# A fused transformer block on 8 cores: the attention's weighing issued in quarters, and the gate's product with the first residual sum made on its own, one unit later

## The chip, the cores and the metric

One Trainium2 chip, 8 cores, one launch. Each core works on its own 4 of the 32 batch rows and exchanges nothing with the others. The metric is the device time in microseconds (us) of the slowest core; lower is better.

## The reference, cut to what matters

All in float32; a sequence has 128 tokens of 128 features, 16 heads of 8 features, a hidden width of 512.

```
x = rmsnorm(tokens) * (1 + 0.1 tanh(scale)) + shift            # FiLM
q, k, v = x @ qkv_w.T + qkv_b ; rotary on q and k
t1   = tokens + masked_attn(q, k, v) @ out_w.T + out_b         # attention 1 (self)
cq   = rmsnorm(t1) @ wq.T + bq ; ck, cv from rmsnorm(side)
upd  = (masked_attn(cq, ck, cv) @ mha_out_w.T + b) * valid     # attention 2 (cross)
gate = sigmoid([t1, upd] @ gate_w.T + gate_b)
t2   = t1 + gate * upd
g, val = rmsnorm(t2) @ gu_w.T + gu_b
out  = t2 + (silu(g) * val) @ down_w.T + down_b
```

The gate's product is a sum of two: t1 with one half of `gate_w`, upd with the other.

## The kernel before

**Units and bursts.** A core has 8 attention units: self-attention of its 4 rows (units 0 to 3), then cross-attention of the same rows (units 4 to 7). TensorE's work is written out by hand. `burst(k)` (L269) makes scores, two score banks of the unit that is started ("a", for the maxima) and two of the unit before it ("b", transposed, for the exponentials) at once, on separate tiles of the array. An odd burst makes the first two a banks of a unit (heads 0 to 7); an even burst makes the other two and the first two b banks of the unit before; the following odd burst makes that unit's last two b banks.

**What follows a burst.** VectorE takes the maximum of every a bank (`maxima`, L860, two a burst). ScalarE takes the exponential of every b bank (`exps`, L693, two a burst: quarters 0 and 1 of a unit after an even burst, 2 and 3 after an odd one; a quarter is 4 heads). TensorE then weighs: `weigh(n, r)` (L337) multiplies the exponentials with the values, half a unit (8 heads, two exps) a call. The stretch of TensorE's own work between an even burst and the next is here called the **short gap**, that after an odd burst the **long gap**.

- Short gap: `out_product(n)` (L358, the projection of self-attention row n), after burst 4 also the keys of the cross-attention ("ck", L463), after burst 6 its values ("cv", L465), after burst 8 a bias ("mob", L468). Nothing else after burst 10.
- Long gap: the maxima turned (`turn_tops`, L330), `weigh(n, 0)`, the root of unit n's mean square turned (`turn_root`, L372), `weigh(n, 1)`, and the cross query ("cq", L444).

**The loop and the tail.** Bursts 0 to 11 are in a loop (L426); bursts 12 to 16 and the gates, the two hidden halves (`hidden_units`, L390) and the `down` products are in an order written out by hand (L469 to L510).

**Engines in order.** Each engine takes its instructions in the order of the program. On VectorE an even burst's step is `divide(n)` (L865), the two maxima, and only then `keep_t1(n)` (L882), which reads out's bank and makes t1. On ScalarE an even burst's step is the two exps, the square of t1 (`square_2`), the copy of ck or cv (`keep_v`, L674) and the mean (`mean_of`); an odd one's is two exps and `keep_top` (L700), the copy of the turned maxima.

**Banks.** PSUM has 8 banks; two of them, G0 and G1, serve all the small products. `take` (L216) gives the one of the two that was taken longer ago and first waits until all readers of its last content are done:

```
k = min((G0, G1), key=lambda i: used[i]) if at is None else at
wait(pe, emptied[k], left[k])
```

So two products that ask without naming a bank get them in turn. In the loop of before, from burst 6 on, the takers are: out G1, cv G0 | mean square G1, tops G0, root G1, cq G0 | out G1, mob G0 | mean square G1, tops G0, root G1, cq G0 | out G1 | mean square G0, tops G1, root G0, cq G1 (bursts 6, 7, 8, 9, 10, 11). In the tail, banks are named.

**The gate.** Only in the tail: `gate_product(b)` (L382) multiplies t1 and, once ScalarE has made upd (`update`, L714), upd, into one bank (L384, L386); ScalarE's `gate_tanh` (L721) reads it; VectorE's `keep_t2` (L895) makes t2 in two steps. From t2 the chain goes by ScalarE (`square_3`), TensorE (`squares_3`), ScalarE (`mean_of`), GpSimd (`root_of`, L539), TensorE (`root_3`) and VectorE (`keep_norm3`) to the hidden products.

Of the kernel before, what the change touches and what calls it, by code (L numbers as in the profile page):

```python
# [67 lines left out]
def build(nc, x_tok, x_feat, side_tok, mask, tables, cols, w_early, w_mid, w_late, gu_rows, out):  # L68
    with ExitStack() as ctx:
# [6 lines left out]
        def bank(name):  # L76
# [44 lines left out]
        att = [sb(f"att{p}", [D, T]) for p in range(2)]  # L121
        t1, sq2, norm2, upd, gate_th, gated, t2, t2_bias, sq3, norm3, result = (sb(n, [D, T]) for n in (
            "t1", "sq2", "norm2", "upd", "gate_th", "gated", "t2", "t2_bias", "sq3", "norm3", "result"))
        hid = sb("hid", [D, NB, CH * S])
# [29 lines left out]
        inverse_set, quotient_set, att_set = sem("inverse_set"), sem("quotient_set"), sem("att_set")  # L154
        sq2_set, gated_set, t2_set, t2_bias_set, sq3_set, stored = (sem(n) for n in (
            "sq2_set", "gated_set", "t2_set", "t2_bias_set", "sq3_set", "stored"))
        filled = [sem(f"bank{k}_filled") for k in range(BANKS)]
# [54 lines left out]
        def _(pe):  # L212
# [123 lines left out]

            def weigh(n, r):  # L337

                ph, b = divmod(n, NB)
                u = n % 2  # L340
                if r == 0:
                    taken(pe, "v" if ph == SELF else "cv")
                    wait(pe, o_taken, n)
                pe.wait_ge(exp_done, NQ * n + 2 * (r + 1))
                for j in range(2):
                    for c in range(4):
                        h = 8 * r + 2 * c + j
# [7 lines left out]
                if r == 1:  # L355
                    mm.then_inc(pv_done, 1)

# [20 lines left out]
            def out_mo(b, at):  # L378
                pe.wait_ge(att_set, NB + b + 1)
                dense(("mo", b), wl[:, W_MO, :], att[CROSS][:, of(b)], 1, at)  # L380

            def gate_product(b, at):  # L382
                to, done = take(("gate", b), 1, at)
                pe.matmul(to[:, 0:S], wl[:, W_GATE, :], t1[:, of(b)], start=True, stop=False)  # L384
                taken(pe, ("mo", b))
                pe.matmul(to[:, 0:S], wl[:, W_GATE + 1, :], upd[:, of(b)], start=False, stop=True).then_inc(done, 1)  # L386

# [38 lines left out]
            for k in range(BURSTS - 5):  # L426
# [3 lines left out]
                if not even:  # L430
                    if k == 1:
                        pe.wait_ge(eye_set, 1)
                    turn_tops(half)
                    if k == 1:
                        rotated(3)
                    if n >= -1:
                        weigh(n + 1, 0)
                    if 0 <= n < NB:
                        turn_root(("r2", n), 2, n)
                    if n >= -1:  # L440
                        weigh(n + 1, 1)
                    if 0 <= n < NB:
                        taken(pe, ("r2", n))
                        dense(("cq", n), wm[:, W_CQ, :], norm2[:, of(n)])  # L444
                    if k == 3:
                        pe.wait_ge(s_normed, 1)
                        turn("side", s_n, 0, NB, 1)
                    continue
                n = (k - 4) // 2
                if 0 <= n < NB:  # L450
                    out_product(n)
                if k == 0:
                    pe.wait_ge(x_normed, PAIRS)
                    turn(("xm", 1), x_n, PB, PB, PB)
                    rotated(2)
# [13 lines left out]
            burst(12)  # L469
            out_mo(0, G0)  # L470
            gate_product(0, G1)
            burst(13)
            turn_tops(6, G0)
            weigh(5, 0)
            squares_3(0, G1)
            weigh(5, 1)
            burst(14)
            out_mo(1, G0)
            root_3(0, G1)
            pe.wait_ge(max_done, NQ * (UNITS - 1) + 2)  # L480
            gate_product(1, G2)
            hidden_units(0, 0, G1)
            burst(15)
            turn_tops(7, G0)
            weigh(6, 0)
            squares_3(1, G2)
            burst(16)
            weigh(6, 1)
            hidden_units(0, 1, G0)
            root_3(1, G2)  # L490
            weigh(7, 0)
            out_mo(2, B0)
            weigh(7, 1)
            gate_product(2, B1)
# [43 lines left out]
        def _(pool):  # L538
# [85 lines left out]
            for ph in range(2):  # L624
                heads = v_pad[ph][:, :, :].rearrange("t b (n c) -> t (b n) c", c=52)
                pool.memset(heads[:, :, 16:17], 1.0).then_inc(pads_set, 1)
                pool.memset(heads[:, :, 35:36], 1.0).then_inc(pads_set, 1)
            pool.wait_ge(pads_set, 5)
# [30 lines left out]
        def _(act):  # L659
# [54 lines left out]
            def update(b):  # L714
                src = full_in(act, ("mo", b))
                if b == 0:
                    act.wait_ge(bias_set, 1)
                act.activation(upd[:, of(b)], src[:, 0:S], ACT.Identity, bias=valid_mo_bias[:, b:b + 1],
                               scale=valid[:, b:b + 1]).then_inc(taken_sem(("mo", b)), 1)

            def gate_tanh(b):  # L721
                src = full_in(act, ("gate", b))
                act.activation(gate_th[:, of(b)], src[:, 0:S], ACT.Tanh, scale=0.5, bias=half_gate_b[:, :]
                               ).then_inc(taken_sem(("gate", b)), 1)

# [45 lines left out]
            for k in range(BURSTS - 5):  # L771
# [27 lines left out]
                if k == 6:  # L799
                    keep_v("cv", CROSS)  # L800
                if 0 <= n < NB:
                    mean_of(("ss2", n), 2, n)
            keep_cross_q(3)
            exps(5, 0)
            update(0)
            exps(5, 1)
            gate_tanh(0)
# [30 lines left out]
        def _(dve):  # L838
# [51 lines left out]
            def keep_norm2(b):  # L890
                src = full_in(dve, ("r2", b))
                dve.scalar_tensor_tensor(norm2[:, of(b)], t1[:, of(b)], col[:, C_SQW:C_SQW + 1], src[:, 0:S],
                                         ALU.mult, ALU.mult).then_inc(taken_sem(("r2", b)), 1)

            def keep_t2(b):  # L895
                taken(dve, ("gate", b))
                dve.scalar_tensor_tensor(gated[:, of(b)], gate_th[:, of(b)], 1.0, upd[:, of(b)],
                                         ALU.add, ALU.mult).then_inc(gated_set, 1)
                dve.wait_ge(gated_set, b + 1)
                dve.scalar_tensor_tensor(t2[:, of(b)], gated[:, of(b)], 0.5, t1[:, of(b)], ALU.mult, ALU.add  # L900
                                         ).then_inc(t2_set, 1)
# [87 lines left out]
            maxima(6, 2)  # L989
            maxima(6, 3)  # L990
            keep_t2(0)
            maxima(7, 0)
# [3 lines left out]
            maxima(7, 3)  # L996
            keep_norm3(0)
            keep_t2(1)
            hidden_1(0)
            divide(6)  # L1000
            keep_norm3(1)
            hidden_2(0)
            divide(7)
            keep_t2(2)
            hidden_1(1)
            keep_result(0)
            keep_t2(3)
            keep_norm3(2)
# [87 lines left out]
```

## Time and profile before

| | us |
|---|---|
| median of 2 runs (87.74 to 87.82) | 87.78 |
| the profiled execution | 88.51 |
| its span on the slowest core (core 2) | 86.7 |
| spans of the 8 cores | 84.9 to 86.7 |

Over the span TensorE's matmuls are busy 77.0 us (89%), its weight loads 59.4 (69%), VectorE 52.5 (61%), ScalarE 45.3 (52%), GpSimd 28.7 (33%); DMA has nearly ended by 18 us. Times in the rows below are microseconds from the start of the span. Matmuls are pipelined and their ends are modelled, so the distance between two starts says more of a matmul's price than its duration. On the critical chain of before, 66% is TensorE and 12% ScalarE.

### The profile page before, as it was taken

Reading aid. Unit: us, or ns where it says so; the run is one execution under the profiler, and the core shown is the slowest. Engines: PE = TensorE matmul, PEld = TensorE weight load, DVE = VectorE, ACT = ScalarE, POOL = GpSimd, SP = SyncE. Lnnn points to the kernel's source line nnn. Section 1 sums busy time; section 2 is a strip of 40 time slices with the busy share of each in tenths; the row PEclk is TensorE's granted clock in tenths of the full one; section 3 lists DMA queues with packets and bytes.
Section 4 is the critical chain, followed back from the end, with each engine's and each line's share of the span. In section 5 each row is a group of like instructions: output and inputs, shape, how many; then the busy total and the mean of one; then the engine's idle time right before and its main releaser. Section 6 shows DMA issues by size and latency. Waiting matters only on the chain.

```text
span 86.7 us, 2711 instructions; the slowest of 8 cores (84.9 to 86.7 us)
## 1 busy us (share of the span) xinstructions
PE 77.0 (89%) x1111; PEld 59.4 (69%) x1111; DVE 52.5 (61%) x132; ACT 45.3 (52%) x116; POOL 28.7 (33%) x63
## 2 busy tenths in 40 slices
PE   3925998799989999999999999798999999999970
PEld 1305596588958567867667567666786879889960
DVE  4510639899657577666866666676711667648340
ACT  2800556658778872872672673863728835521200
POOL 7940032846910224624623723704200300340000
PEclk9999999999999999999999999999999999999999
DMA  1545697600000000000000000000000000100111
GB/s 30 95 65 184 151 318 166 283 0 8 4 8 0 4 8 0 0 0 8 0 0 8 0 4 8 0 0 8 0 0 0 8 0 0 30 0 8 30 30 30
DMA packets 2484, 3.24 MB, mean 37 GB/s; under 512 B 412, under 2 KB 1820, under 8 KB 2472
## 3 DMA queue, kind: packets, MB, share of 16 engines
q1 hardware_dynamic: 2184, 2.99, 11.8%
q10 hardware_dynamic: 288, 0.08, 1.0%
q8 instruction: 9, 0.15, 0.6%
q14 instruction: 3, 0.02, 0.1%
HBM read 2.80 MB, written 0.26 MB: 35 GB/s over the span
## 4 chain that ended last, share of the span: by engine, by line
PE 66%; ACT 12%; DMA 7%; issue 5%; DVE 5%; SPq 0%; DVEq 0%
PE ps_a L319 10%; ACT probs L697 8%; DMA we<-w_early 7%; PE ps_o L349 6%; PE ps_b L325 5%; PE ps_g L256 5%; PE ps_g L399 4%; PE ps_g L319 4%; PE ps_g L267 4%; PE ps_a L301 3%; PE ps_g L413 3%; PE ps_b L399 2%; PE ps_g L262 2%; PE ps_b L311 2%; PE ps_g L247 2%
## 5 line engine op out<-in xcount | busy, mean ns | idle before, releaser
L697 ACT ACTIVATE probs<-ps_b 128x512 f32<-128x512 f32 x30 | 16.7, 595 | 12.3 <-PE ps_b L325 12.3
L325 PE MATMUL ps_b<-by_head,keys 32*128 32x128 f32 x240 | 17.7, 275 | 0.0
L862 DVE TENSOR_REDUCE top<-ps_a 128x4 f32<-128x512 f32 x21 | 13.8, 683 | 5.8 <-PE ps_a L319 3.2
L319 PE MATMUL ps_a<-keys,by_head 32*128 32x128 f32 x168 | 17.0, 275 | 0.0
L325 PEld LDWEIGHTS ps_b<-by_head,keys 32*128 32x128 f32 x240 | 16.2, 186 | 0.0
L319 PEld LDWEIGHTS ps_a<-keys,by_head 32*128 32x128 f32 x168 | 15.7, 186 | 0.2
L349 PE MATMUL ps_o<-probs,v_pad 128*32 128x128 f32 x256 | 10.3, 279 | 0.7 <-ACT probs L697 0.2
L541 POOL TENSOR_TENSOR rt<-ms,minus_half 128x1 f32<-128x1 f32 x8 | 4.4, 552 | 18.4 <-ACT ms L708 18.4
L319 PE MATMUL ps_g<-keys,by_head 32*128 32x128 f32 x72 | 10.1, 274 | 0.0
L319 PEld LDWEIGHTS ps_g<-keys,by_head 32*128 32x128 f32 x72 | 9.3, 187 | 0.0
L349 PEld LDWEIGHTS ps_o<-probs,v_pad 128*32 128x32 f32 x256 | 6.0, 109 | 2.9 <-ACT probs L697 1.8
L591 POOL TENSOR_TENSOR by_head<-cross_q,col 128x512 f32<-128x512 f32 x4 | 4.5, 1127 | 10.0 <-ACT cross_q L690 10.0
L862 DVE TENSOR_REDUCE top<-ps_g 128x4 f32<-128x512 f32 x9 | 6.2, 684 | 2.4 <-PE ps_a L319 2.4
L311 PE MATMUL ps_b<-top_t,ones_mask 32*128 32x512 bf16 x30 | 7.2, 385 | 0.4
L232 PE MATMUL ps_b<-warm 128*128 128x512 bf16 x13 | 5.7, 593 | 1.3 <-POOL warm L609 1.3
L256 PEld LDWEIGHTS ps_g<-xm,we 128*128 128x128 f32 x32 | 5.4, 260 | 1.6 <-issue 1.5
L256 PE MATMUL ps_g<-xm,we 128*128 128x128 f32 x32 | 5.9, 352 | 0.6 <-ACT xm L671 0.6
L301 PE MATMUL ps_a<-ones_mask,pick 32*128 32x512 bf16 x21 | 6.1, 383 | 0.4 <-ACT by_head L685 0.4
L870 DVE STREAM_TRANSPOSE turned<-ps_o 128x256 f32<-128x256 f32 x8 | 3.6, 450 | 4.4 <-PE ps_o L349 4.4
L703 ACT ACTIVATE top_t<-ps_g 128x512 bf16<-128x512 bf16 x8 | 4.8, 601 | 1.1 <-PE ps_g L334 1.1
L605 POOL CAST top_part<-top 128x16 bf16<-128x16 f32 x8 | 2.0, 255 | 9.1 <-DVE top L862 8.7
L545 POOL TENSOR_TENSOR rt<-ms,minus_half 128x2 f32<-128x2 f32 (+1 forms) x3 | 2.4, 813 | 7.7 <-ACT ms L741 6.7
(174 smaller groups left out, 161.9 us busy)
## 6 DMA issues: line engine op xcount, KB each, us to landing
wl<-w_late SPq DMA_DIRECT2D x1, 960.0 KB, 6.4
x_in<-x_tok SPq DMA_DIRECT2D x2, 128.0 KB, 2.4
we<-w_early SPq DMA_DIRECT2D x1, 256.0 KB, 5.3
s_in<-side_tok SPq DMA_DIRECT2D x1, 256.0 KB, 3.3
wm<-w_mid SPq DMA_DIRECT2D x1, 256.0 KB, 3.6
x_t<-x_feat SPq DMA_DIRECT2D x1, 256.0 KB, 3.9
out<-result SPq DMA_DIRECT2D x4, 64.0 KB, 1.5
we<-w_early SPq DMA_DIRECT2D x1, 128.0 KB, 6.3
```

What stands on the lines that cost most here:

```text
L232: pe.matmul(ps_b[k % 2][:, :], warm[:, 0:128], warm[:, :], start=True, stop=True)
L256: mm = pe.matmul(to[:, of(i)], we[:, w, :], xm[:, of(b)], start=True, stop=True)
L301: pe.matmul(bank_of_a(n, j)[:, :].rearrange("q (h k) -> q h k", h=HT), pick[rows, :], ones_mask[rows, of(b)].unsqueeze(1).to_broadcast([QU ...
L311: pe.matmul(bank_of_b(n, j)[:, :], ones_mask[rows, of(b)], top_t[rows, n % 2, :], start=True, stop=False)
L319: mm = pe.matmul(bank_of_a(n, j)[:, of(h)], by_head[ph][rows, b, h, :], keys[ph][rows, of(b)], start=False, stop=h == HT - 1)
L325: mm = pe.matmul(bank_of_b(n, j)[:, of(h)], keys[ph][rows, of(b)], by_head[ph][rows, b, h, :], start=False, stop=h == HT - 1)
L349: mm = pe.matmul(ps_o[32 * c:32 * c + 32, u * 256:(u + 1) * 256].rearrange("p (b r q) -> p r b q", r=2, q=32)[:, r], v_pad[ph][:, b, at:at ...
L399: mm = pe.matmul(to[:, of(j)], wl[:, at + j, :], norm3[:, of(b)], start=False, stop=j == CH - 1)
L591: pool.tensor_tensor(by_head[CROSS][:, b, :, :], cross_q[:, of(b)].unsqueeze(1).to_broadcast([D, HT, S]), col[:, C_HEAD:C_HEAD + HT].unsqu ...
L697: act.activation(probs[:, n % 2, j * HT * S:(j + 1) * HT * S], bank_of_b(n, j)[:, :], ACT.Exp, scale=SCALE).then_inc(exp_done, 1)
L703: act.activation(top_t[:, n % 2, :], src[:, :].bitcast(BF16)[:, 0:HT * S], ACT.Copy).then_inc(taken_sem(("top", n)), 1)
L862: dve.tensor_reduce(top[:, n, HT * j:HT * (j + 1)], bank_of_a(n, j)[:, :].rearrange("p (h k) -> p h k", h=HT), AX.X, ALU.max, negate=True) ...
```

## The change

1. `weigh(n, first, last)` takes quarters (4 heads, one exps) in place of halves, and each quarter waits for its own exps only. The order of heads in the output and the place of the constant-one columns in the padded values follow.
2. In the loop, quarter 0 of a unit moves from the long gap to the short gap before it, behind out_product. In the tail the quarters are spread in a similar way.
3. The gate's product with t1 becomes a product of its own, `gate_of_t1(b)`, with a bank of its own: for rows 0 to 2 in the short gap of the unit after, between out_product and the weighing; for row 3 in the tail. ScalarE copies it to SBUF (`keep_gate_t1`).
4. `gate_product` makes only the part of upd. VectorE adds the copy to it (`add_gate`), and ScalarE's tanh reads that sum from SBUF.

```diff
-            def weigh(n, r):
+            def weigh(n, first, last=None):
...
-                pe.wait_ge(exp_done, NQ * n + 2 * (r + 1))
...
+                for i in range(first, (first if last is None else last) + 1):
+                    if i == 0:
+                        taken(pe, "v" if ph == SELF else "cv")
+                        wait(pe, o_taken, n)
+                    pe.wait_ge(exp_done, NQ * n + i + 1)
...
+            def gate_of_t1(b, at=None):
+
+                if b == 0:
+                    pe.wait_ge(wl_s, 16)
+                to, done = take(("gate_t1", b), 1, at)
+                taken(pe, ("out", b))
+                pe.matmul(to[:, 0:S], wl[:, W_GATE, :], t1[:, of(b)], start=True, stop=True).then_inc(done, 1)
+
             def gate_product(b, at):
                 to, done = take(("gate", b), 1, at)
-                pe.matmul(to[:, 0:S], wl[:, W_GATE, :], t1[:, of(b)], start=True, stop=False)
                 taken(pe, ("mo", b))
-                pe.matmul(to[:, 0:S], wl[:, W_GATE + 1, :], upd[:, of(b)], start=False, stop=True).then_inc(done, 1)
+                pe.matmul(to[:, 0:S], wl[:, W_GATE + 1, :], upd[:, of(b)], start=True, stop=True).then_inc(done, 1)
...
                     if n >= -1:
-                        weigh(n + 1, 0)
+                        weigh(n + 1, 0 if n < 0 else 1, 1)
                     if 0 <= n < NB:
                         turn_root(("r2", n), 2, n)
                     if n >= -1:
-                        weigh(n + 1, 1)
+                        weigh(n + 1, 2, 3)
...
                 if 0 <= n < NB:
                     out_product(n)
+                    if n >= 1:
+                        gate_of_t1(n - 1)
+                    weigh(n + 1, 0)
...
             burst(12)
             out_mo(0, G0)
+            gate_of_t1(3, G1)
+            weigh(5, 0)
             gate_product(0, G1)
             burst(13)
             turn_tops(6, G0)
-            weigh(5, 0)
+            weigh(5, 1)
             squares_3(0, G1)
-            weigh(5, 1)
+            weigh(5, 2, 3)
             burst(14)
             out_mo(1, G0)
             root_3(0, G1)
+            weigh(6, 0)
             pe.wait_ge(max_done, NQ * (UNITS - 1) + 2)
             gate_product(1, G2)
             hidden_units(0, 0, G1)
+            weigh(6, 1)
             burst(15)
             turn_tops(7, G0)
-            weigh(6, 0)
             squares_3(1, G2)
+            weigh(6, 2)
             burst(16)
-            weigh(6, 1)
+            weigh(6, 3)
             hidden_units(0, 1, G0)
+            weigh(7, 0)
             root_3(1, G2)
-            weigh(7, 0)
+            weigh(7, 1, 2)
             out_mo(2, B0)
-            weigh(7, 1)
+            weigh(7, 3)
             gate_product(2, B1)
...
+            def keep_gate_t1(b):
+                src = full_in(act, ("gate_t1", b))
+                act.activation(gate_t1[:, of(b)], src[:, 0:S], ACT.Copy).then_inc(taken_sem(("gate_t1", b)), 1)
+
             def gate_tanh(b):
-                src = full_in(act, ("gate", b))
-                act.activation(gate_th[:, of(b)], src[:, 0:S], ACT.Tanh, scale=0.5, bias=half_gate_b[:, :]
-                               ).then_inc(taken_sem(("gate", b)), 1)
+                taken(act, ("gate", b))
+                act.activation(gate_th[:, of(b)], gate_in[:, of(b)], ACT.Tanh, scale=0.5, bias=half_gate_b[:, :]
+                               ).then_inc(gate_set, 1)
...
                 if k == 6:
                     keep_v("cv", CROSS)
+                if 1 <= n < NB:
+                    keep_gate_t1(n - 1)
                 if 0 <= n < NB:
                     mean_of(("ss2", n), 2, n)
             keep_cross_q(3)
             exps(5, 0)
             update(0)
+            keep_gate_t1(3)
             exps(5, 1)
             gate_tanh(0)
...
+            def add_gate(b):
+                src = full_in(dve, ("gate", b))
+                taken(dve, ("gate_t1", b))
+                dve.tensor_tensor(gate_in[:, of(b)], src[:, 0:S], gate_t1[:, of(b)], ALU.add
+                                  ).then_inc(taken_sem(("gate", b)), 1)
+
             def keep_t2(b):
-                taken(dve, ("gate", b))
+                dve.wait_ge(gate_set, b + 1)
...
             divide(7)
+            add_gate(2)
             keep_t2(2)
             hidden_1(1)
             keep_result(0)
+            add_gate(3)
             keep_t2(3)
```

`add_gate(0)` and `add_gate(1)` stand directly ahead of `keep_t2(0)` and `keep_t2(1)` in the same way.

## Rows read from the trace of the kernel before

**Rows 1.** The page: the span, and busy time by engine
```profile
span 86.7 us, 2711 instructions; the slowest of 8 cores (84.9 to 86.7 us)
PE 77.0 (89%) x1111; PEld 59.4 (69%) x1111; DVE 52.5 (61%) x132; ACT 45.3 (52%) x116; POOL 28.7 (33%) x63
```

**Rows 2.** Critical chain (start, us, what), short gap after burst 10
```profile
47.74 1.07 ACT probs L697 x2
48.86 0.37 PE ps_b L311
```

**Rows 3.** Timeline of TensorE, tail: start, us, operation, [idle before it]
```profile
69.50 0.65 PE L349 MATMUL ps_o<-probs,v_pad 128*32 128x128 f32 x16
70.08 0.49 PE L267 MATMUL ps_b<-att,wl 128*128 128x128 f32 x2
70.50 0.64 PE L349 MATMUL ps_o<-probs,v_pad 128*32 128x128 f32 x16
```

**Rows 4.** Timeline, burst 3's long gap: the second half weighed, the next product
```profile
25.42 0.65 PE L349 MATMUL ps_o<-probs,v_pad 128*32 128x128 f32 x16 [0.24 <-ACT probs L697]
26.00 0.66 PE L247 MATMUL ps_g<-eye,s_n 128*128 128x128 f32 x4
```

**Rows 5.** Timeline, short gap after burst 4: exps, ck, and burst 5
```profile
27.98 1.08 ACT L697 ACTIVATE probs<-ps_b 128x512 f32<-128x512 f32 x2 [0.39 <-PE ps_b L325]
28.13 1.02 PE L267 MATMUL ps_g<-side_t,wm 128*128 128x512 f32 x2
29.09 0.39 PE L301 MATMUL ps_a<-ones_mask,pick 32*128 32x512 bf16 x2
```

**Rows 6.** Timeline, after burst 6: cv, t1, burst 7, keep_v, mean square
```profile
34.73 1.06 PE L262 MATMUL ps_g<-wm,side_t 128*128 128x128 f32 x8
35.68 0.34 DVE L887 SCALAR_TENSOR_TENSOR t<-ps_g,out_bias,x_t 128x128 f32<-128x128 f32 x1
35.71 0.38 PE L301 MATMUL ps_a<-ones_mask,pick 32*128 32x512 bf16 x1
36.27 0.59 ACT L677 ACTIVATE v_pad<-ps_g 128x512 f32<-128x512 f32 x1
36.48 0.38 PE L370 MATMUL ps_g<-mean_col,sq 128*128 128x1 f32 x2
```

**Rows 7.** Timeline, after burst 8: mob, burst 9's b banks, t1
```profile
41.33 0.28 PE L366 MATMUL ps_g<-col,wl 128*128 128x1 f32 x2
41.82 0.86 PE L311 MATMUL ps_b<-top_t,ones_mask 32*128 32x512 bf16 x2
42.28 0.34 DVE L887 SCALAR_TENSOR_TENSOR t<-ps_g,out_bias,x_t 128x128 f32<-128x128 f32 x1
```

**Rows 8.** Timeline, end of burst 9's long gap: keep_top, cq
```profile
45.16 0.61 ACT L703 ACTIVATE top_t<-ps_g 128x512 bf16<-128x512 bf16 x1
45.91 0.48 PE L267 MATMUL ps_g<-norm,wm 128*128 128x128 f32 x2
```

**Rows 9.** Timeline of ScalarE: two activations of 128 columns
```profile
46.43 0.37 ACT L690 ACTIVATE cross_q<-ps_g,col 128x128 f32<-128x128 f32 x1 [0.66 <-PE ps_g L267]
57.60 0.30 ACT L728 ACTIVATE sq<-t 128x128 f32<-128x128 f32 x1
```

**Rows 10.** Timeline, tail: rows 2 and 3 from gate to root
```profile
72.54 0.25 DVE L897 SCALAR_TENSOR_TENSOR gated<-gate_th,upd 128x128 f32<-128x128 f32 x1
72.93 0.60 ACT L732 ACTIVATE hid<-ps_g 128x512 f32<-128x512 f32 x1 [0.74 <-PE ps_g L399]
74.23 0.28 DVE L922 SCALAR_TENSOR_TENSOR result<-ps_g,t_bias 128x128 f32<-128x128 f32 x1
74.54 0.37 ACT L723 ACTIVATE gate_th<-ps_a,half_gate_b 128x128 f32<-128x128 f32 x1 [0.47 <-PE ps_a L386]
75.13 0.55 POOL L541 TENSOR_TENSOR rt<-ms,minus_half 128x1 f32<-128x1 f32 x1 [7.16 <-ACT ms L708]
75.83 0.29 PE L376 MATMUL ps_b<-eye,rt 128*128 128x128 f32 x1
```

More of the change, by code:

```diff
@@ L121, in build @@
         att = [sb(f"att{p}", [D, T]) for p in range(2)]
-        t1, sq2, norm2, upd, gate_th, gated, t2, t2_bias, sq3, norm3, result = (sb(n, [D, T]) for n in (
-            "t1", "sq2", "norm2", "upd", "gate_th", "gated", "t2", "t2_bias", "sq3", "norm3", "result"))
+        t1, sq2, norm2, upd, gate_t1, gate_in, gate_th, gated, t2, t2_bias, sq3, norm3, result = (sb(n, [D, T]) for n in (
+            "t1", "sq2", "norm2", "upd", "gate_t1", "gate_in", "gate_th", "gated", "t2", "t2_bias", "sq3", "norm3", "result"))
         hid = sb("hid", [D, NB, CH * S])
@@ L154, in build @@
         inverse_set, quotient_set, att_set = sem("inverse_set"), sem("quotient_set"), sem("att_set")
-        sq2_set, gated_set, t2_set, t2_bias_set, sq3_set, stored = (sem(n) for n in (
-            "sq2_set", "gated_set", "t2_set", "t2_bias_set", "sq3_set", "stored"))
+        sq2_set, gate_set, gated_set, t2_set, t2_bias_set, sq3_set, stored = (sem(n) for n in (
+            "sq2_set", "gate_set", "gated_set", "t2_set", "t2_bias_set", "sq3_set", "stored"))
         filled = [sem(f"bank{k}_filled") for k in range(BANKS)]
@@ L335, in turn_tops @@
                 mm.then_inc(done, 1)
-            def weigh(n, r):
+            def weigh(n, first, last=None):
                 ph, b = divmod(n, NB)
                 u = n % 2
-                if r == 0:
-                    taken(pe, "v" if ph == SELF else "cv")
-                    wait(pe, o_taken, n)
-                pe.wait_ge(exp_done, NQ * n + 2 * (r + 1))
-                for j in range(2):
-                    for c in range(4):
-                        h = 8 * r + 2 * c + j
+                for i in range(first, (first if last is None else last) + 1):
[3 more added lines that the diff above has]
+                    pe.wait_ge(exp_done, NQ * n + i + 1)
+                    r, j = divmod(i, 2)
+                    for c in range(HT):
+                        h = HT * i + c
                         at = 26 * h - 8 * j
@@ L354, in weigh @@
                             start=(j == 0), stop=(j == 1))
-                if r == 1:
-                    mm.then_inc(pv_done, 1)
+                    if i == NQ - 1:
+                        mm.then_inc(pv_done, 1)
             def out_product(b):
@@ L624, in _ @@
             for ph in range(2):
-                heads = v_pad[ph][:, :, :].rearrange("t b (n c) -> t (b n) c", c=52)
-                pool.memset(heads[:, :, 16:17], 1.0).then_inc(pads_set, 1)
-                pool.memset(heads[:, :, 35:36], 1.0).then_inc(pads_set, 1)
+                heads = v_pad[ph][:, :, :].rearrange("t b (r j c w) -> t (b r) j c w", j=2, c=HT, w=26)
+                pool.memset(heads[:, :, 0, :, 16:17], 1.0).then_inc(pads_set, 1)
+                pool.memset(heads[:, :, 1, :, 9:10], 1.0).then_inc(pads_set, 1)
             pool.wait_ge(pads_set, 5)
@@ L990, in _ @@
             maxima(6, 3)
+            add_gate(0)
             keep_t2(0)
@@ L997, in _ @@
             keep_norm3(0)
+            add_gate(1)
             keep_t2(1)
@@ L1054 @@
     down_w = list(given["down_w"].reshape(D, CH, D).transpose(1, 0, 2))
-    kept = np.arange(D).reshape(2, 4, 2, HD).transpose(1, 0, 2, 3).reshape(-1)
+    kept = np.arange(D).reshape(2, 2, 4, HD).transpose(2, 0, 1, 3).reshape(-1)
     shared = {
```

## The prediction, as it was put on record before the change was run

> **What bounds the kernel now.** I read the page first: TensorE is busy for 89% of the span [rows 1]. That alone does not say which wait ends last, so next comes the critical chain. In the loop it alternates between TensorE and ScalarE: after a burst the two exps follow, 1.07 us, and only then the second b bank of the next burst begins [rows 2]. A gap of TensorE thus has a floor of about 1.1 us, and TensorE's own work in it is free up to there and costs its full price beyond. The timelines then show which gaps are full. The short gap after burst 10 has free room, that after burst 8 some. Those after bursts 4 and 6 have none: ck ends just as burst 5 begins, when the exps (to 29.06) are done as well [rows 5], and cv fills TensorE until burst 7 [rows 6]. The change puts more work into these gaps, and takes it from long gaps that wait for exps at their end. So the question is what each gap's last wait is, and, as the two shared banks are handed out in turn, whose reader the new order waits for.
>
> **Price of a quarter.** A half from start to next start is 70.08 - 69.50 = 0.58 us [rows 3], so a quarter is 0.29. A full product after weighing takes 70.50 - 70.08 = 0.42 [rows 3], which includes a weight load that nothing hides; I take 0.1 for each product that starts after TensorE has stood still (bounds 0 and 0.2), for cv and mob, 0.2 in all.
>
> **Long gap after burst 3: -0.25.** Only the fourth quarter has to wait for the last exps; the third goes into the 0.24 of idle ahead of the second half [rows 4]. The next product starts about 0.25 earlier. Nothing else is due there later than that.
>
> **Short gap after burst 4: +0.71.** weigh(1, 0) waits for the first exps, 27.98 + 0.54 = 28.52 (half the pair) [rows 5]. It starts at 28.55 and ends at 28.84; behind it is queued ck, which takes 29.09 - 28.13 = 0.96 [rows 5]. Burst 5 begins at 29.80 in place of 29.09.
>
> **Short gap after burst 6: +1.32.** Here the bank decides. The takers of the two banks are now out G1, gate_of_t1 G0, cv G1, so cv must wait for out's reader. That is `keep_t1`, behind both maxima on VectorE: it runs from 35.68 to 36.02 [rows 6]. cv, before at 34.73, starts at about 36.05, and takes 0.98 as before [rows 6]. gate_of_t1 (at most the 0.42 of a product after weighing [rows 3]) and the quarter (0.29) would end at 34.73 + 0.42 + 0.29 = 35.44, fit within this wait and cost nothing; without it they would cost 0.7 by themselves.
>
> **In burst 7: +0.20.** The mean square now asks for G0, which ScalarE's `keep_gate_t1` must have read, and that stands behind `keep_v` of cv. Burst 7 begins at 37.03 on the old clock, and its mean square is due 36.48 - 35.71 = 0.77 later, at 37.80 [rows 6]. keep_v runs from 37.08 for 0.59 [rows 6] and the copy for 0.37 [rows 9], overlapping a little: read at about 37.95. Bounds: 0 and 0.4. The nearest rows for the copy are 0.37 (from PSUM, with a bias column) and 0.30 (from SBUF, without) [rows 9]; it reads PSUM, so I take 0.37. Both rows agree with the price that follows to 0.02. The Trainium skill, "ScalarE: Activation LUTs", section on what ACT_TABLE_LOAD costs, prices an activation with immediate scale and bias at 186 ns + 0.833 ns an element, 0.29 us here, as only column operands add 93 ns each; a Copy has none, and by that price the sum would be 0.07 us lower in each of the two places where a copy is on the path, 90.5 in place of 90.7.
>
> **Short gap after burst 8: +0.57.** The same turn of the banks: out G0, gate_of_t1 G1, mob G0. mob, before at 41.33, waits for t1, which ends at 42.62 [rows 7]. It starts at 42.65 and with about 0.2 (two matmuls that together take 0.28, ends overlapping [rows 7]) ends at 42.86. The second b bank began at 41.82 + 0.86 - 0.39 = 42.29 [rows 7]. After burst 10 there is no third product: the quarter starts when the first exps end, 47.74 + 0.54 = 48.28, and ends at 48.57, before the 48.86 at which burst 11 gets its second b bank [rows 2]: 0. The cover is the second exps; without it gate_of_t1 and the quarter would show, 0.7.
>
> **Long gaps after bursts 5, 7, 9, 11: -0.10 each, -0.40.** A quarter less would be -0.29, but cq takes the bank of the turned maxima, and so waits for `keep_top`, 45.16 + 0.61 = 45.77 [rows 8]. cq can start at 45.81, not 45.62, against 45.91 before. What is late next is this read. Bounds: -0.29 and 0.
>
> **Tail: +0.55.** Moved quarters: the one ahead of burst 15 costs 0.29, and the copy ahead of exps(5, 1) delays burst 13 by about 0.25; both come back where halves have become quarters (after burst 13 and after burst 16), so by the second hidden half of row 0 I take 0. The matmuls of t1 and gate saved for rows 2 and 3 fill time that TensorE then waits for upd. What stays is the new chain gate, add, tanh. For row 2, VectorE's `gated` started at 72.54 straight after divide(7) [rows 10]; now the add goes there, 0.28 by the nearest VectorE operation that reads 128 columns of PSUM [rows 10], and the tanh, 0.37, can only start at 72.92. Behind this tanh on ScalarE are queued the hidden tanh of row 1 (72.93, now 73.20) and the update of row 3; behind `gated` on VectorE, hidden_1(1), the result of row 0 (74.23, now 74.53), and then the add of row 3, 74.78 to 75.06. So row 3's tanh goes from 74.54 to about 75.1, and with it the mean of row 2 queued behind it, GpSimd's root (75.13) and its turn (75.83) [rows 10], for which the hidden products wait; from there to the end TensorE has no slack. Bounds: 0 (if something else is later there) and 0.9 (if row 3's tail is late once more).
>
> Edits that cost nothing: the constant columns (the same count of memsets, long before they are read), the order of weights (made before launch), and the extra reads in SBUF.
>
> **Sum.** -0.25 + 0.71 + 1.32 + 0.20 + 0.57 - 0.40 + 0.55 + 0.20 = +2.90 us. Against the profiled execution, 88.51 with a span of 86.7 and 1.8 around it, that makes a span of 89.6 and 91.4; the median of the runs is 0.73 below the profiled execution, so 87.78 + 2.90 = 90.7.
>
> **Rivals.**
> - *The shared banks are always free in time* (not slower). If cv, mob and cq never waited for a reader, cv would start when the quarter ends, 35.44, for +0.71, burst 8's gap and burst 7 would cost nothing, and each long gap would give the whole 0.29: -0.25 + 0.71 + 0.71 - 1.16 = 0.0 with a covered tail, 87.8; a tail that gains two products, 0.4, gives 87.4. It decides whether VectorE has read out by 35.44; the row says 36.02, and `take` has no other choice, so only an earlier `keep_t1` helps, which the change does not make. Chance 0.09, nearly half of it for over 2% faster.
> - *A covered tail and whole quarters*: 2.90 - 0.55 - 0.76 = 1.6, 89.4. For it: the order of the tail leaves TensorE waiting at the root of row 2 in any case, and a small shift of keep_top frees cq. Against: the waits of rows 8. Chance 0.14.
> - *Every new start from rest costs its weight load*: four quarters behind waits and three products at 0.2, and the tail at 0.9, make +3.8 to +4, 91.7. Chance 0.07.
> - The forecast as worked out, 89.6 to 91.5 with its bounds: chance 0.70.
>
> **Numbers.** 2% is about what a measurement here can tell from no change, 86.0 to 89.5. Slower by over 2%: nearly all of the forecast, the third rival and a third of the second, 0.80; within: 0.16; faster: 0.04. The range goes from 89.0 (second rival with its own play) to 91.5.
>
> **What would show it.** Right: TensorE idle before cv (L262) and before mob, released by VectorE's t1; ck behind the quarter, burst 5 some 0.7 later than its exps; cq about 0.1 earlier within its gap, straight after keep_top; in the tail a tanh of row 3 released by the add, and the root of row 2 half a microsecond later against burst 12. Wrong: cv that starts before t1 is made, long gaps shorter by 0.3, a root of row 2 as early as before; then the sum falls to 1 or less.

## The result, and the profile after

The changed kernel is slower: 93.1 us median (92.26 to 94.46, 11 runs) against 88.24 for the kernel before beside it, ratio 1.0535 with a 95% interval of 1.0481 to 1.0589. The forecast was slower, 90.7 with a range of 89.0 to 91.5: direction and place were right, the size was not. The ratio leaves out executions over 1.5% slower than the fastest of the same kernel; of the changed kernel these had a clock of 0.945 to 0.963 on one or two single cores, the profiled one (core 3 below) among them.

The page of the changed kernel's slowest core, its spans of two cores, and shares of the critical chain:

```profile
span 92.0 us, 2730 instructions; the slowest of 8 cores (89.1 to 92.0 us)
PE 78.8 (86%) x1111; PEld 58.6 (64%) x1111; DVE 53.8 (58%) x136; ACT 46.2 (50%) x120; POOL 28.4 (31%) x63
PEclk9997599999999999999999999999996699999999
PE 59%; DVE 12%; ACT 11%; DMA 7%; issue 7%; POOL 1%; SPq 0%; DVEq 0%
...
core 2: 90.4 us, clock 1.000
core 3: 92.0 us, clock 0.963
```

Against [rows 1], TensorE has as many matmuls and a smaller share; on the chain VectorE stands at 12% (5% on the page of before). The 66 in the clock line is core 3 alone and comes last below. All other readings in this section are from core 2, at full clock, as in [rows 2 to 10].

The gaps, from the timeline of core 2 (start, us, operation, idle before it and what ended it). After burst 4, which answers to [rows 5]:

```profile
27.18 1.09 ACT L714 ACTIVATE probs<-ps_b 128x512 f32<-128x512 f32 x2 [0.18 <-PE ps_b L325]
27.92 0.43 PE L351 MATMUL ps_o<-probs,v_pad 128*32 128x128 f32 x8 [0.44 <-ACT probs L714]
28.27 1.13 PE L267 MATMUL ps_g<-side_t,wm 128*128 128x512 f32 x2
29.33 0.39 PE L301 MATMUL ps_a<-ones_mask,pick 32*128 32x512 bf16 x2
```

TensorE stands still until the first exps is done, then come the quarter (0.35 to the next start) and ck (1.06). After burst 6, against [rows 6]:

```profile
35.87 0.34 DVE L911 SCALAR_TENSOR_TENSOR t<-ps_g,out_bias,x_t 128x128 f32<-128x128 f32 x1
36.27 1.16 PE L262 MATMUL ps_g<-wm,side_t 128*128 128x128 f32 x8 [0.35 <-DVE t L911]
37.97 0.27 ACT L740 ACTIVATE gate_t<-ps_g 128x128 f32<-128x128 f32 x1
38.38 0.35 PE L372 MATMUL ps_g<-mean_col,sq 128*128 128x1 f32 x2 [0.18 <-ACT gate_t L740]
```

cv starts when VectorE has read out's bank, and within burst 7 the mean square starts when ScalarE has read the gate's product with its copy: the two bank waits of the prediction, named by the trace. After burst 8 [rows 7], and at the end of burst 9's long gap [rows 8]:

```profile
44.12 0.34 DVE L911 SCALAR_TENSOR_TENSOR t<-ps_g,out_bias,x_t 128x128 f32<-128x128 f32 x1
44.60 0.35 PE L368 MATMUL ps_g<-col,wl 128*128 128x1 f32 x2 [0.44 <-DVE t L911]
44.90 0.39 PE L311 MATMUL ps_b<-top_t,ones_mask 32*128 32x512 bf16 x2
47.77 0.60 ACT L720 ACTIVATE top_t<-ps_g 128x512 bf16<-128x512 bf16 x1
48.52 0.46 PE L267 MATMUL ps_g<-norm,wm 128*128 128x128 f32 x2 [0.15 <-ACT top_t L720]
```

The tail, against [rows 10]: the add, the tanh that waits for it (1.55 of idle), row 3's tanh, and the root of row 2 for which TensorE now waits; above them the quarter ahead of burst 15, and TensorE's wait for row 2's upd:

```profile
65.94 0.43 PE L351 MATMUL ps_o<-probs,v_pad 128*32 128x128 f32 x8
66.30 0.39 PE L311 MATMUL ps_b<-top_t,ones_mask 32*128 32x512 bf16 x2
...
74.53 0.46 PE L395 MATMUL ps_b<-upd,wl 128*128 128x128 f32 x2 [0.28 <-ACT upd L735]
75.65 0.25 DVE L922 TENSOR_TENSOR gate_in<-ps_b,gate_t 128x128 f32<-128x128 f32 x1
75.94 0.40 ACT L744 ACTIVATE gate_th<-gate_in,half_gate_b 128x128 f32<-128x128 f32 x1 [1.55 <-DVE gate_in L922]
78.14 0.40 ACT L744 ACTIVATE gate_th<-gate_in,half_gate_b 128x128 f32<-128x128 f32 x1 [0.77 <-DVE gate_in L922]
78.77 0.55 POOL L558 TENSOR_TENSOR rt<-ms,minus_half 128x1 f32<-128x1 f32 x1 [7.75 <-ACT ms L725]
79.46 0.29 PE L378 MATMUL ps_b<-eye,rt 128*128 128x128 f32 x1 [0.44 <-POOL rt L558]
```

**Where the time went.** On every core whose clock is full from burst 0 on, the same stretch has the same length in every profile, to about 0.02 us, so kernels can be compared stretch by stretch. A stretch runs from the start of a burst's last score bank to that of the next; "end" is the start of the last `down` product (83.30 in before, 86.94 in the changed kernel). Worked out from the starts in the timelines of TensorE (us, core 2 of both):

| stretch | before | changed | difference | forecast |
|---|---|---|---|---|
| burst 3 to 4 | 3.59 | 3.38 | -0.21 | -0.25 |
| 4 to 5 (ck) | 2.53 | 3.56 | +1.03 | +0.71 |
| 5 to 6 | 4.04 | 4.02 | -0.02 | -0.10 |
| 6 to 7 (cv) | 2.56 | 4.00 | +1.44 | +1.42 |
| 7 to 8 | 4.04 | 4.24 | +0.20 | +0.10 |
| 8 to 9 (mob) | 2.53 | 3.29 | +0.76 | +0.67 |
| 9 to 12 | 10.61 | 10.57 | -0.04 | -0.20 |
| 12 to 14 | 6.13 | 6.21 | +0.08 | 0 |
| 14 to 15 | 4.23 | 4.63 | +0.40 | 0 |
| 15 to 16 | 3.14 | 3.14 | 0 | 0 |
| 16 to end | 16.90 | 17.49 | +0.59 | +0.55 |
| burst 0 to end | 68.79 | 73.02 | +4.23 | +2.90 |

(The forecast's 0.2 for weight loads stands with cv and mob.) The medians differ by 4.9, the ratio makes 4.7 us at 88: 0.5 to 0.6 is not in this table. Nor is the time before burst 0, which differs from core to core (12.7 to 14.5 us in the profile of before, 12.7 to 14.3 in that of the changed kernel) and has a part in which core is the slowest.

### The profile page after: what moved, and what is told of

It is laid out like the page before. It is cut to its first block, busy times and chain, and to the rows that moved or that the text cites. A ratio compares the mean times of both kernels' runs of the same rounds, so it can differ in the third digit from the quotient of the medians.

```text
span 92.0 us, 2730 instructions; the slowest of 8 cores (89.1 to 92.0 us)
## 1 busy us (share of the span) xinstructions
PE 78.8 (86%) x1111; PEld 58.6 (64%) x1111; DVE 53.8 (58%) x136; ACT 46.2 (50%) x120; POOL 28.4 (31%) x63
## 4 chain that ended last, share of the span: by engine, by line
PE 59%; DVE 12%; ACT 11%; DMA 7%; issue 7%; POOL 1%; SPq 0%; DVEq 0%
PE ps_a L319 9%; DMA we<-w_early 7%; PE ps_o L351 6%; PE ps_b L325 5%; ACT probs L714 5%; PE ps_g L256 5%; DVE top L886 4%; PE ps_g L319 4%; PE ps_a L301 3%; PE ps_g L267 3%; PE ps_g L262 2%; PE ps_g L372 2%; PE ps_g L422 2%; PE ps_b L408 2%; ACT top_t L720 2%
## 5 line engine op out<-in xcount | busy, mean ns | idle before, releaser
L325 PE MATMUL ps_b<-by_head,keys 32*128 32x128 f32 x240 | 18.3, 284 | 0.0
L325 PEld LDWEIGHTS ps_b<-by_head,keys 32*128 32x128 f32 x240 | 17.0, 195 | 0.0
L351 PE MATMUL ps_o<-probs,v_pad 128*32 128x128 f32 x256 | 12.8, 287 | 1.3 <-ACT probs L714 1.3
L351 PEld LDWEIGHTS ps_o<-probs,v_pad 128*32 128x32 f32 x256 | 5.4, 109 | 5.3 <-issue 2.5
L311 PE MATMUL ps_b<-top_t,ones_mask 32*128 32x512 bf16 x30 | 6.5, 391 | 0.0
L256 PEld LDWEIGHTS ps_g<-xm,we 128*128 128x128 f32 x32 | 4.7, 231 | 1.8 <-issue 1.8
L256 PE MATMUL ps_g<-xm,we 128*128 128x128 f32 x32 | 5.2, 323 | 0.7 <-ACT xm L688 0.6
```

The source lines that it names most:

```text
L256: mm = pe.matmul(to[:, of(i)], we[:, w, :], xm[:, of(b)], start=True, stop=True)
L311: pe.matmul(bank_of_b(n, j)[:, :], ones_mask[rows, of(b)], top_t[rows, n % 2, :], start=True, stop=False)
L325: mm = pe.matmul(bank_of_b(n, j)[:, of(h)], keys[ph][rows, of(b)], by_head[ph][rows, b, h, :], start=False, stop=h == HT - 1)
L351: mm = pe.matmul(ps_o[32 * c:32 * c + 32, u * 256:(u + 1) * 256].rearrange("p (b r q) -> p r b q", r=2, q=32)[:, r], v_pad[ph][:, b, at:at ...
```

## The experiments

Two parts can be had by themselves. The first keeps the quarters and undoes the gate.

**e1_quarters_only**: the changed kernel with gate_product, gate_tanh and keep_t2 as before, and without keep_gate_t1 and add_gate.

```diff
-                    if n >= 1:
-                        gate_of_t1(n - 1)
                     weigh(n + 1, 0)
...
-            gate_of_t1(3, G1)
             weigh(5, 0)
```

> The changed kernel with the gate as before (t1 and upd into one bank, tanh from PSUM, no copy, no add), so only the weighing in quarters is left, in loop and tail. Theory A (two causes that overlap in the short gap after burst 6: the quarter's price after bursts 4 and 6, and the turn of the banks that the gate's extra product brings after bursts 6 and 8): the start-to-start from burst 4 to 5 stays long (about 3.55 us, before 2.50), from burst 6 to 7 it is about 3.5 (before 2.55, changed kernel 4.01), cv starts behind the quarter and not behind VectorE's t1, burst 8 to the second b bank of burst 9 about 2.7 (before 2.53, changed kernel 3.30). Sum: some 2.0 us over before, 90 us. Theory B (the quarters cost nothing by themselves, the banks and the gate's chain are all of it): within 0.5 us of before. Theory C (quarters are the whole loss, dearer in weight loads than halves): 92 us or more.

Ratio 1.0323 (1.0261 to 1.0385). Stretches: 4 to 5 3.55, 6 to 7 3.59, 8 to 9 2.81, 12 to 13 3.14 (before 2.88), 14 to 15 4.63, the end 16.97; 71.53 in all, +2.74. cv and mob come straight behind the quarter, with no idle before them (core 3):

```profile
35.69 0.43 PE L351 MATMUL ps_o<-probs,v_pad 128*32 128x128 f32 x8 [0.43 <-ACT probs L704]
36.05 1.16 PE L262 MATMUL ps_g<-wm,side_t 128*128 128x128 f32 x8
...
43.65 0.38 PE L368 MATMUL ps_g<-col,wl 128*128 128x1 f32 x2
```

Theory A in place, dearer than the 2.0 that I gave it: the quarters alone cost 2.7. Theories B and C fall.

**e2_gate_only**: the changed kernel with the quarters in pairs where the halves stood, in loop and tail.

```diff
-                        weigh(n + 1, 0 if n < 0 else 1, 1)
+                        weigh(n + 1, 0, 1)
-                    weigh(n + 1, 0)
```

> The changed kernel with the weighing in the places of before (two quarters a call, each waiting for its own exps), so only the gate's part of the change is left: product with t1 in the short gap, ScalarE's copy, VectorE's add. Theory A: cv waits for VectorE's t1 as in the changed kernel, burst 6 to 7 about 3.9 us; mob waits for t1, burst 8 to the second b bank of burst 9 about 3.2; burst 4 to 5 back at 2.50; tail about 0.4 longer than before by row 3's tanh behind the add. Sum: some +2.5 us, 90.5 us. So e1 and e2 together come to more than the changed kernel's loss, since the gap after burst 6 pays the quarter inside the wait for t1. Theory B: as the changed kernel, about 93. Theory C: within 0.5 us of before.

Ratio 1.0405 (1.0333 to 1.0476). 4 to 5 2.53, the long gap 5 to 6 4.02, 6 to 7 4.00, 7 to 8 4.24, 8 to 9 3.29, 14 to 15 4.27, the end 17.43; 71.57 in all on a core at full clock, +2.78. Theory A holds. 6 to 7 and 8 to 9 are those of the changed kernel to 0.01: while cv and mob wait for t1, a quarter is free. That is the overlap: e1 and e2 sum to +5.52, 1.29 more than both parts together. Three stretches are counted twice, with 1.03 after burst 6, 0.28 after burst 8 and 0.27 from burst 12 to 13; against them stands what both runs gain by the own waits of the quarters, 0.21 of it from burst 3 to 4.

**e3_t1_first**

```diff
+                if k in (6, 8):
+                    keep_t1(n)
                 for step in a_steps(k):
                     maxima(*step)
-                if even and 0 <= n < NB:
+                if even and 0 <= n < NB and k not in (6, 8):
                     keep_t1(n)
```

> The changed kernel with VectorE's keep_t1 ahead of the two maxima after bursts 6 and 8 in place of behind them; nothing else. It takes away what cv and mob wait for. Theory A (cv and mob stand behind t1's read of out's bank): cv starts right behind the quarter, burst 6 to 7 falls from 4.01 to about 3.5 us; mob starts behind the quarter, burst 8 to the second b bank of burst 9 falls from 3.30 to about 2.7; some 1.0 to 1.2 us less from burst 2 to the end. Rival (cv and mob are late because the quarter and its weight loads are slow, the t1 that ends last by the trace is a coincidence): both stretches stay as they are, or grow as the maxima come 0.3 later.

6 to 7 fell to 3.59, 8 to 9 to 2.81, all else within 0.02: 72.12, 0.9 less (I had written 1.0 to 1.2). The rows of core 0 show t1 done by 34.04, and cv and mob with no idle before them:

```profile
33.69 0.35 DVE L911 SCALAR_TENSOR_TENSOR t<-ps_g,out_bias,x_t 128x128 f32<-128x128 f32 x1 [0.81 <-PE ps_g L363]
34.45 1.16 PE L262 MATMUL ps_g<-wm,side_t 128*128 128x128 f32 x8
42.28 0.38 PE L368 MATMUL ps_g<-col,wl 128*128 128x1 f32 x2
```

The bank wait is shown, by taking it away. What stays, 3.59 and 2.81, is the price of the quarter in e1, to 0.01.

**e5_no_quarter_at_4**

```diff
-                        weigh(n + 1, 0 if n < 0 else 1, 1)
+                        weigh(n + 1, 0 if n < 1 else 1, 1)
                     if n >= 1:
                         gate_of_t1(n - 1)
-                    weigh(n + 1, 0)
+                        weigh(n + 1, 0)
```

> The changed kernel with the first quarter of unit 1 left in the long gap after burst 5; units 2 to 4 keep theirs in the short gaps. Theory A (the gap after burst 4 is full with ck, so the quarter and its wait for exps are paid in full there): burst 4 to 5 falls from 3.56 to 2.50 us, the stretch after burst 5 grows by at most 0.05, as keep_top and not the weighing ends it; burst 6 to 7 stays at 4.00, since there cv waits for t1 and the quarter is free. Some 1.0 us less in all from burst 0 to the end, 72.0 in place of 73.0. Rival (the work is only moved, the long gap pays it back): the stretch after burst 5 grows by 0.3 or more.

4 to 5 2.53, 5 to 6 4.02 as in the changed kernel, 6 to 7 4.00: 72.00. A quarter that costs 1.03 in the short gap costs nothing in the long one. Theory A.

**e6_quarter_later**

```diff
-            weigh(6, 1)
             burst(15)
             turn_tops(7, G0)
+            weigh(6, 1)
```

> The changed kernel with the second quarter of unit 6 behind turn_tops(7), where TensorE stands still for 0.55 us until the square of t2 is made, in place of ahead of burst 15. Theory A (a quarter ahead of burst 15 is paid in full, and hidden behind it): burst 14 to 15 falls from 4.63 to about 4.25 us, burst 15 to 16 stays at 3.14, the tail from burst 16 at 17.5: 0.4 less in all. Rival (what the quarter costs there comes back in the tail anyway, since row 2's chain ends it): the stretch falls, and the tail grows by the same.

14 to 15 4.27, 15 to 16 3.14, the end 17.49: 72.66. Theory A to 0.04; nothing comes back later.

**e7_tail_gate_as_before**: for rows 2 and 3 gate_product makes both parts, and the tanh reads them.

```diff
+                if b >= 2:
+                    pe.matmul(to[:, 0:S], wl[:, W_GATE, :], t1[:, of(b)], start=True, stop=False)
...
-            add_gate(2)
-            add_gate(3)
```

> The changed kernel with the gates of rows 2 and 3 as before (t1 and upd into one bank, tanh from PSUM, no add); their products with t1 and the copies in the loop are still made, and not used. Theory A (the add between gate and tanh delays tanh, hidden tanh, update and the mean of row 2): the tail from burst 16 to the last product falls from 17.49 to about 17.0 us (before 16.90), and TensorE waits no longer for the root of row 2. Rival (the tail is longer because of the order of the quarters of unit 7): it stays at 17.4 or more.

The end took 16.97 (72.50 in all), and the root of row 2 is turned without a wait: of the 0.59, 0.52 is the add in the gates of rows 2 and 3, and the 0.07 that stays is that of e1, the quarters. Theory A.

**e8_cq_in_roots_bank**: the kernel before, with weigh in pairs of quarters in the places of the halves, and cq in another bank.

```diff
-                        dense(("cq", n), wm[:, W_CQ, :], norm2[:, of(n)])
+                        dense(("cq", n), wm[:, W_CQ, :], norm2[:, of(n)], 1, held_at[("r2", n)][0])
```

> The kernel before with two edits: each quarter waits for its own exps only (no quarter moved to another gap, gate as before), and cq takes the bank of the turned root, which VectorE has read once the normed row that cq needs is made, in place of the bank of the turned maxima, which ScalarE's keep_top reads last. Theory A (in the long gap the read of the turned maxima holds cq, so a gap with less or earlier weighing gains nothing): with the bank changed, each of the four long gaps after bursts 5, 7, 9 and 11 gets 0.10 to 0.20 us shorter, and the gap after burst 3 0.21: 0.6 to 1.0 us in all, ratio 0.989 to 0.993. Rival (the weighing itself and VectorE's normed row end the gap): the four gaps change by under 0.05 and only the 0.21 stays, ratio 0.997.

Ratio 0.9924 (0.9897 to 0.9951, 12 runs): the fastest version here. 3 to 4 3.38, and each of the four long gaps 3.91 (before 4.04): 0.13 each, 67.98 in all. Of the 0.13, 0.02 is the own waits, which e2 has with cq in its old bank (4.02), and 0.11 the bank. Timelines of core 0, at burst 9 and, with the weight load and what ended its idle, at burst 11:

```profile
43.28 0.60 ACT L705 ACTIVATE top_t<-ps_g 128x512 bf16<-128x512 bf16 x1
43.43 0.34 DVE L894 SCALAR_TENSOR_TENSOR norm<-t,col,ps_g 128x128 f32<-128x128 f32 x1
43.92 0.46 PE L267 MATMUL ps_g<-norm,wm 128*128 128x128 f32 x2
...
50.32 0.30 PEld L267 LDWEIGHTS ps_g<-norm,wm 128*128 128x128 f32 x2 [0.21 <-DVE norm L894]
```

cq starts 0.64 after keep_top does. Before it was 45.91 - 45.16 = 0.75 [rows 8], and in the changed kernel, where the trace names keep_top, 48.52 - 47.77 = 0.75 again. In the kernel before, the half of weighing ahead of cq ended at the same time (core 2):

```profile
45.33 0.64 PE L349 MATMUL ps_o<-probs,v_pad 128*32 128x128 f32 x16
```

At 0.58 a half [rows 3] that makes 45.91 too. Weighing and read held cq alike, and taking away one of them gains 0.02 (e2, and the changed kernel). Theory A for the bank once the quarters wait by themselves; the bank without their own waits was not run. With both edits, the trace puts the end of the gap down to the row that VectorE has normed.

**e11_quarter_at_10**: e8 with unit 4's first quarter behind out_product after burst 10.

```diff
+                    if n == 3:
+                        weigh(n + 1, 0)
```

> The kernel before with own waits for each quarter and cq in the root's bank (as in the earlier run), and the first quarter of unit 4 moved to the short gap after burst 10, the one that has nothing but out_product. Theory A (there the quarter is covered by the second exps, and in the long gap weighing, no longer keep_top, comes just ahead of cq): the short gap stays (burst 10 to the second b bank of burst 11 within 0.03 of 2.53 us), the long gap after burst 11 gets some 0.05 shorter than in the earlier run, as VectorE's normed row is ready right after; ratio about 0.992, no different from the earlier run within what can be measured. Rival (a quarter in a short gap always costs its 0.3): that gap grows by 0.3.

Ratio 0.9941 (0.9918 to 0.9964), not to be told from e8. 10 to 12 takes 6.43 in both, 67.98 in all: the quarter is free there, and its absence from the long gap gives nothing, 0.05 less than I expected, since cq now waits for the normed row: it starts 0.49 after that row's step does (50.09 to 50.58), as in e8 (43.43 to 43.92).

**e12_mended**: the changed kernel with the edits of e3 and e6, cq's bank of e8, and only unit 4's quarter moved.

```diff
-                    weigh(n + 1, 0)
+                    if n == 3:
+                        weigh(n + 1, 0)
```

> The changed kernel with the found losses taken out one by one: quarters of units 1 to 3 left in the long gaps (only unit 4's moves to the short gap), t1 ahead of the maxima after bursts 6 and 8, cq in the bank of the turned root, the second quarter of unit 6 behind turn_tops(7); the gate's product with t1, its copy and the add stay as the change made them. Theory A: burst 4 to 5 2.50, burst 6 to 7 about 3.2 (cv still waits for t1, made right after out), burst 8 to the second b bank of burst 9 about 2.55, the long gaps about 0.13 shorter than before, burst 14 to 15 4.27, the tail still 17.5 as the add is still in row 2's chain: 69.6 to 69.9 us from burst 0 to the last product (before 68.8, changed kernel 73.0), so still slower than before. Rival (the gate made early is a gain once the waits are gone): under 68.8.

69.89 in all, +1.1 on before: 6 to 7 3.25, 7 to 8 4.13, 8 to 9 2.75 (0.2 more than expected, as mob still waits 0.31 for t1, now made right after out), the end 17.49. e11, with the same bank for cq and the same weighing in the loop, takes 67.98: the early product with t1, and what is left of the moved quarters in the tail, cost 1.91 even with the worst waits gone, 0.71 of it after burst 6 and 0.58 in the end.

**e4_fill** and, with more executions, **e10_fill_again**; beside the second, the changed kernel as it is, **e9_changed_again**. The extra products, whose result the next product overwrites, stand in squares_3 as shown, and in the same way ahead of the wait for att_set in out_mo:

```diff
+                if b == 1:
+                    for _ in range(2):
+                        pe.matmul(to[:, :], warm[:, 0:128], warm[:, :], start=True, stop=True)
                 pe.wait_ge(sq3_set, b + 1)
```

> The changed kernel with two extra bf16 products of zeros (128x128x512 each) into the bank that the next product overwrites, ahead of two waits of the tail: the mo product of row 1 and the mean square of row 1, where TensorE stands still for 0.35 and 0.55 us. Theory K (the part of the loss that the undisturbed cores do not show, about 0.4 us of 4.7, comes from single cores whose granted clock drops to half for some microseconds right after these waits, about 1.6 us for such a core): with the waits filled no core falls below a mean clock of 0.975 in an execution, the slowest core is within 1 us of the median core, and the median time falls from 93.1 by 0.4 to 1.0 us. Rival (the drops are chance, or come from load and not from standing still): cores at 0.963 remain in most executions and the time stays at 93.1 or rises.

> The changed kernel once more, unchanged, beside the next one, to count how often single cores fall below a mean clock of 0.975. Theory K (standing still in the tail brings the drops): in more than half of the executions the slowest core is one of these; ratio about 1.053. Rival (chance): they are as rare as in the kernel before, where 6 of 24 executions shown so far had one.

> The changed kernel with the two waits of the tail filled with extra products of zeros, as in the earlier run, with more executions. Theory K: cores below 0.975 in clearly fewer executions than in the changed kernel beside it, in at most a quarter, and a median 0.4 to 1.0 us lower, ratio about 1.047, which is the schedule's 4.2 us alone. Rival: as many drops, the same median.

(The count in the expectation of e9 is wrong: of the 24 executions of the kernel before, 4 had such a core, not 6.) Ratios: filled 1.0485 (1.0417 to 1.0554) and 1.0527 (1.0499 to 1.0556), unfilled again 1.0551 (1.0503 to 1.0599). The fill leaves every stretch as it is, 73.02 in all. A core below a mean clock of 0.975 was in 12 of all 18 executions of the changed kernel (6 of the 12 that the ratios use), in 2 of 9 filled ones, in 5 of the 39 of the kernel before whose cores are on record, and but for one of these it was the slowest of its execution.

This points the way of theory K, but the mean is a coarse sign. A core can be at half clock before burst 0, in the kernel before too (core 1: 0.51 from 8.5 to 12.0 us), and a core that drops once and late has a mean of 0.977 to 0.981 (e2, e5, e7). In the profiles, where a drop can be placed, a core fell to half clock later than burst 0 in five of the eight with the early product and no fill (e2, e3, e5, e7 and the changed kernel; six cores of 64), on none of the 16 cores of the two filled ones, and on none of the 32 of before, e1, e8 and e11. The ratios' intervals overlap and 2 of 9 filled executions still had a core below 0.975: it is not settled.

## Why the prediction was right or wrong

- **Direction and most of the waits: right.** ck stands behind the quarter (e5), cv and mob behind t1's read of out's bank (e3), the mean square behind the copy, row 3's tanh and row 2's root behind the add (e7). None of these waits is in the trace of before; they came from following the two banks through the new order. Three steps failed: the size of the gap after burst 4, the quarters in the tail put at nothing, and the gain in the long gaps.
- **Gap after burst 4, +0.71, measured +1.03: mis-sized.** I let the first exps end at half the pair's 1.08 and the quarter start 0.03 later, 0.57 after the exps did. TensorE started 0.74 after (27.18 to 27.92): one exps lasts 0.60 on the page of the profile, so the first of the overlapping pair ends at 27.78, and the quarter starts 0.14 behind it. The quarter took 0.35, not 0.29. ck behind it took 1.06, not 0.96; in the trace its weight load starts with it (28.27), where before it began 0.11 ahead (28.02, ck 28.13). That makes 0.17 + 0.06 + 0.10.
- **Moved quarters of the tail, "come back", 0: wrong, +0.48.** The quarter ahead of burst 15 costs 0.40 net (0.36 by e6; the other 0.04 is in e8 too), the copy ahead of exps(5, 1) 0.17 (12 to 13, as in e2). That 13 to 14 is 0.09 shorter is no return of the copy: e8, which has none, is as much shorter there by the own waits. The end got no shorter by less weighing after burst 16 (e1: 16.97 against 16.90): TensorE then stands 0.28 for row 2's upd (74.53).
- **Long gaps, -0.10 each: nothing to gain, -0.02 each.** I read [rows 8] as if cq could start 0.04 after keep_top's end. It starts 0.14 to 0.15 after that end, 0.75 after keep_top's start, in both kernels, so the read held cq before already, just as long as the weighing did. That cq would come 0.1 earlier, a sign named for being right, did not happen.
- **Burst 6 to 7 +1.44 against +1.42, and burst 8 +0.76 against +0.67: right to 0.1.** The quarter and gate_of_t1 were indeed free within the wait (e2).
- **Burst 7, +0.22 against +0.20: right in place, in part by luck in size.** The copy took 0.27 where I had taken 0.37, but the mean square started 0.14 after its end (38.24 to 38.38), which I had not counted.
- **The tail's chain, +0.55: right,** 0.52 by e7.
- **The copy's price.** It took 0.26 to 0.28, so the nearest row by operand, 0.30 [rows 9], and the estimate from the Trainium skill, "ScalarE: Activation LUTs", section on what ACT_TABLE_LOAD costs (0.29), were the better choice than my 0.37. Only one of the two copies on the path is a term of the sum, the other having been put at 0, so that estimate makes 90.6, not 90.5.
- **The third rival** (+3.8 to +4) lies nearer to 4.23, but by chance: its 0.9 in the tail measured 0.59, and weight loads showed with about the 0.1 that I had taken, not 0.2 (cv 36.27 to 37.36, 1.09 where it was 0.98).
- **What was in no term: the clock.** The sum followed one core at full clock, and the metric is the slowest of 8. In the profile of e2, core 0 (columns: stretch, length, busy us and count of TensorE, its loads, VectorE, ScalarE, GpSimd, then granted clock, DMA share, GB/s):

```profile
42.00:43.00 1.00, 0.03 (x1) 0.00 (x0) 0.96 (x3) 0.59 (x3) 0.55 (x2) 1.00 0.00 0
43.00:44.50 1.50, 1.39 (x28) 1.25 (x28) 0.45 (x2) 0.47 (x2) 0.29 (x2) 1.00 0.00 0
44.50:48.00 3.50, 3.50 (x50) 2.41 (x53) 1.64 (x3) 1.84 (x4) 0.55 (x1) 0.53 0.02 5
```

TensorE stands still for 1.08 us ahead of mob, works on at full clock, and then its clock is at half (0.53 over the last stretch); burst 9 to 10 takes 5.34 in place of 4.02, 1.32 us lost on that core (and on core 6), not on the six others. Core 3 of the changed kernel shows the same after the waits around burst 15: 0.51 from 69.5 to 73.0 us, and 19.04 from burst 16 to the end in place of 17.49. The Trainium skill, "TensorE: Matmul & The Clock Gate", Part 1, says that an array left idle goes back to half its clock; the two levels agree with this trace, while the fall came on two cores of eight with the same schedule.

The clock is not shown to be all of the 0.5 to 0.6 above. Of the executions that the ratios use, those of the changed kernel with a core below 0.975 average 93.30 us (6), those without 92.65 (6), and the kernel before without one 88.10 (34). Without any such core the kernels are still 4.55 apart, 0.3 more than the stretches: about half of the rest has no cause shown here.

The misses of the table sum to 1.33: 0.32 after burst 4, 0.48 for the tail's quarters and copy, 0.04 for its chain, 0.24 in the long gaps after bursts 5, 9 and 11, 0.25 in the rest.

## What to carry to other kernels

Where small products take turns on two banks, one more taker changes the bank, and so the wait, of every product after it: write the sequence of takers and readers out for the new order, and look when each reader, in its own engine's order, gets there. Work moved into a gap that ends with TensorE's own work costs its full price and its wait, and work taken from a gap that ends with another engine's read gives almost nothing; find the last wait of both gaps first (here a change of one bank gave 0.11 a gap, and no moved quarter gave anything). A term set to zero because it "comes back" needs a row in which it comes back.

## What the runs showed of the hardware that I had not expected

Stretches of a program at full clock repeat to 0.02 us over cores, executions and even kernels (4.02 from burst 5 to 6 in the changed kernel and in e1 to e7), so one profiled execution settles schedule questions of 0.05 us that the times of the slowest core (92.3 to 94.5) cannot. And stands of 0.5 to 1.1 us, with dense work around them, were followed on some cores by a clock of half (1.3 to 1.6 us lost: 5.34 against 4.02 in e2, and an end of 18.95 against 17.49 on one core of e3), on others, with the same schedule, by nothing.
